# Four PSUM banks for the turned units of the absolute-difference head, and products three units behind

## What was changed

The turned units of this head go round four banks of PSUM, and the product of a unit is issued three units after its turning; before, it was two banks and two units. The other heads that use the function keep two and two. The wait ahead of a unit's turning names the unit that had that bank before, in this pair or the last.

```diff
--- before.py
+++ after.py
@@ -615,7 +615,9 @@
             kn_sb = a.sb("kn", [P, BANK], F32R)
             qn_sb = a.sb("qn", [P, R, 2, 2])
             root = a.sb("root", [P, R, 2])
-        t_ps = a.ps("t_ps", [P, 2, BANK])
+
+        TURNED, BEHIND = (4, 3) if l1 else (2, 2)
+        t_ps = a.ps("t_ps", [P, TURNED, BANK])
         o_ps = a.ps("o_ps", [P, 2, BANK])
         O_AT = QW
         v_in = a.pair("v_in")
@@ -819,15 +821,15 @@
 
                         pe.wait_ge(p_ready, PIECES * g + 2 * (c * KT * P // W + 1))
 
-                    if c < 2:
-
-                        pe.wait_ge(low_ready, len(SPLIT) * g + c + 1)
-                    else:
-                        wait_taken(g, c - 2)
+
+                    if c >= TURNED:
+                        wait_taken(g, c - TURNED)
+                    elif not (isinstance(k, int) and k == 0 and r == 0):
+                        wait_taken(g - 1, UNITS - TURNED + c)
                     for j in range(KT):
                         for t in range(2):
                             at = (c * KT + j) * P
-                            mm = pe.transpose(t_ps[:, c % 2, j * QW + t * P:j * QW + (t + 1) * P],
+                            mm = pe.transpose(t_ps[:, c % TURNED, j * QW + t * P:j * QW + (t + 1) * P],
                                               s_sb[:, r, t, at:at + P], ident[:, :])
                     mm.then_inc(t_ready, 1)
 
@@ -866,15 +868,15 @@
                 for c in range(UNITS):
                     if old:
                         turn(c)
-                    if old and c >= 2:
-                        times_v(c - 2)
+                    if old and c >= BEHIND:
+                        times_v(c - BEHIND)
                     if c % 2 == 0:
                         make_scores(c // 2)
                     if last and c == 3:
                         turn_back()
                 if old:
-                    times_v(UNITS - 2)
-                    times_v(UNITS - 1)
+                    for c in range(UNITS - BEHIND, UNITS):
+                        times_v(c)
 
             pairs(pe, body)
 
@@ -931,11 +933,11 @@
                     if c in BY_VECTOR:
                         dve.wait_ge(t_ready, R * UNITS + UNITS * g + c + 1)
                         dve.wait_ge(pv_done, UNITS * g + c + 1)
-                        dve.tensor_copy(t_sb[:, c % TB, 0, :], t_ps[:, c % 2, :]).then_inc(high_here, 1)
+                        dve.tensor_copy(t_sb[:, c % TB, 0, :], t_ps[:, c % TURNED, :]).then_inc(high_here, 1)
                         dve.wait_ge(high_here, len(BY_VECTOR) * g + BY_VECTOR.index(c) + 1)
                     else:
                         dve.wait_ge(high_ready, len(BY_SCALAR) * g + BY_SCALAR.index(c) + 1)
-                    dve.tensor_tensor(t_sb[:, c % TB, 1, :], t_ps[:, c % 2, :], t_sb.bitcast(F32)[:, c % TB, 0, :],
+                    dve.tensor_tensor(t_sb[:, c % TB, 1, :], t_ps[:, c % TURNED, :], t_sb.bitcast(F32)[:, c % TB, 0, :],
                                       ALU.subtract).then_inc(low_ready, 1)
 
                 def take_output():
@@ -990,7 +992,7 @@
                     act.wait_ge(pv_done, i + 1)
 
                     to = whole_sb[:, WHOLE.index(c) % 3, :] if c in WHOLE else t_sb[:, c % TB, 0, :]
-                    act.copy(to, t_ps[:, c % 2, :]).then_inc(high_ready, 1)
+                    act.copy(to, t_ps[:, c % TURNED, :]).then_inc(high_ready, 1)
 
                 def exponentiate(m):
                     k, r = mid
```

## The computation

```python
def _l1(q, k, v):                       # B=2, 4096 tokens, 64 wide
    d = jnp.sum(jnp.abs(q[:, :, None, :] - k[:, None, :, :]), axis=-1)
    return jnp.einsum('bnm,bme->bne', jax.nn.softmax(-d, axis=-1), v)
```

## Baseline

| what | value |
|---|---|
| time, median of 3 runs | 13763.69 us (13761.81 to 13766.22) |
| span of the profiled execution | 13763.3 us |
| stage of the change (its first load of scores to the first turned unit of the next stage, about) | 11446 to 12110 us |
| TensorE busy in 11600 to 11900 us, per 100 us | 91.4 |
| ScalarE busy, same stretch | 89.3 |
| VectorE busy, same stretch | 83.0 to 83.5 |
| granted TensorE clock, same stretch | 1.00 |
| DMA share, same stretch | 0.53 to 0.56 |

### Profiler output for the unedited kernel

One profiled execution on the slowest core, in us unless ns is written; L12 is line 12 of the kernel. 1 busy time (PEld: TensorE's weight loads), 2 busy tenths in 40 slices (PEclk: granted clock), 3 DMA queues, 4 the chain that ended last, 5 costly groups with the idle time before them and its releaser, 6 DMA issues. The chain is left out here.

```text
span 13763.3 us, 257138 instructions
## 1 busy us (share of the span) xinstructions
PE 12922.9 (94%) x97380; PEld 11648.7 (85%) x97380; DVE 11597.0 (84%) x13074; ACT 11256.6 (82%) x13047; POOL 8364.8 (61%) x5488
## 2 busy tenths in 40 slices
PE   8999879999999999999999999999999998989975
PEld 6878669999999999999999999999978766878863
DVE  3444679999999999999999999999978787878842
ACT  3323569999999999999999999999967677889931
POOL 0000279999999999999999999999800000000056
PEclk9999989999999999999999999999999999999977
DMA  3010442232232233233223223313200004510065
GB/s 105 16 34 16 142 135 79 75 92 89 67 92 89 67 90 94 67 87 95 67 86 95 79 72 98 93 55 101 64 29 26 29 28 181 219 35 25 6 213 178
DMA packets 1124554, 1138.76 MB, mean 83 GB/s; under 512 B 119520, under 2 KB 993056, under 8 KB 1115744
## 3 DMA queue, kind: packets, MB, share of 16 engines
q1 hardware_dynamic: 1054736, 901.72, 21.4%
q0 software_dynamic: 69456, 233.27, 5.5%
HBM read 726.23 MB, written 408.62 MB: 82 GB/s over the span
## 5 line engine op out<-in xcount | busy, mean ns | idle before, releaser
L1892 ACT ACTIVATE distances_diff<-distances_aq,distances_aks 128x1024 f32<-128x1024 f32 x7680 | 7998.2, 1140 | 168.3 <-DMA distances_aq<-rows 123.9
L1853 PE MATMUL distances_d_ps<-ident,distances_diff 128*128 128x128 f32 x61440 | 7218.8, 276 | 112.6 <-ACT distances_diff L1892 107.7
L1853 PEld LDWEIGHTS distances_d_ps<-ident,distances_diff 128*128 128x128 f32 x61440 | 6700.3, 141 | 565.2 <-ACT distances_diff L1892 508.3
L1812 POOL TENSOR_TENSOR distances_p_acc<-distances_p_acc,distances_p_max 128x1024 f32<-128x1024 f32 x2048 | 4887.7, 2387 | 71.7
L1908 DVE SCALAR_TENSOR_TENSOR distances_m_ps<-distances_bq,distances_dks,distances_m_ps 128x1024 f32<-128x1024 f32 x2560 | 3287.3, 1284 | 29.0 <-DMA distances_bq<-rows 26.7
L1908 DVE SCALAR_TENSOR_TENSOR distances_m_ps<-distances_fq,distances_dks,distances_m_ps 128x1024 f32<-128x1024 f32 x2560 | 3289.2, 1285 | 7.7 <-DMA distances_fq<-rows 3.9
L1807 POOL TENSOR_SCALAR distances_p_max<-distances_pq,distances_pks 128x1024 f32<-128x1024 f32 x2048 | 2280.2, 1119 | 3.9 <-DMA distances_pq<-rows 3.1
L747 POOL DMA_DIRECT2D attended<-l_o x64 | 45.6, 713 | 1523.0 <-DVE l_o L960 1450.7
L421 PE MATMUL attend_o_ps<-attend_v,attend_t 128*128 128x256 f32 x4096 | 957.6, 380 | 0.0
L379 POOL DMA_DIRECT2D t<-attend_o x64 | 34.6, 541 | 1316.4 <-DVE attend_o L505 1316.4
L421 PEld LDWEIGHTS attend_o_ps<-attend_v,attend_t 128*128 128x128 f32 x4096 | 748.9, 190 | 87.2
(11 more groups left out here) (258 smaller groups left out, 15995.3 us busy)
## 6 DMA issues: line engine op xcount, KB each, us to landing
dist<-distances_d SPq DMA_DIRECT2D x512, 512.0 KB, 3.6
distances_d<-dist SPq DMA_DIRECT2D x256, 512.0 KB, 5.4
l_s<-dist SPq DMA_DIRECT2D x32, 4096.0 KB, 12.1
distances_aq<-rows SPq DMA_DIRECT2D x80, 1536.0 KB, 15.7
distances_fq<-rows SPq DMA_DIRECT2D x32, 1536.0 KB, 9.0
distances_bq<-rows SPq DMA_DIRECT2D x32, 1536.0 KB, 10.7
parts<-project_sT POOLq DMA_DIRECT2D x32, 1152.0 KB, 5.7
distances_pq<-rows POOLq DMA_DIRECT2D x16, 1536.0 KB, 7.9
```

The source lines that it names most:

```text
L1812: pool.tensor_tensor(p_acc[:, u, :], p_acc[:, u, :], p_max[:, n % 3, :], ALU.add).then_inc(sum_done, 1)
L1853: mm = pe.matmul(d_ps[:, par, t * P:(t + 1) * P], src[:, t * P:(t + 1) * P], ident[:, :], is_transpose=True, start=start and t * P % BANK ...
L1892: act.activation(diff[:, (N_SCALAR * g + n) % TURN, :], aq_sb[:, n, :], ACT.Abs, bias=aks_sb[:, half, t, n:n + 1], scale=0.5).then_inc(abs ...
```

## Forecast, written ahead of the run

ScalarE was taken as nearest to setting the stage's pace, at 19.8 us a pair. Of its 1.0 us a pair waiting for turned units, 0.7 us x 32 = 22 us would go, giving 13741 us, range 13728 to 13760 us.

## Timing with the edit

About level: a run takes 0.25% less time than it did.

The changed kernel took 13730.17 us (median, 13721.59 to 13736.44), the kernel before, timed beside it, 13763.01 us (13755.67 to 13768.71): 32.8 us less, a ratio of 0.9975 with a 95% interval of 0.9968 to 0.9982.

The account below looks back on a forecast made before the run.

Parts of the forecast that it names:

- ScalarE's wait for the shift: Before a pair's first copies, ScalarE idles until VectorE's shift ends: 1.1 us a pair, which the change can't reach.
- TensorE stands still at the start of a pair: TensorE waits 1.44 us until unit 0 is subtracted and its bank free; four banks let it turn units 2 and 3 then.
- TensorE will stand about a us before the turning back: After unit 3, TensorE must turn back the last pair's output, which VectorE copies only behind its first minimum: about a us.
- unit 5 stays 0.33 us late: Behind TensorE's stand before the turning back, unit 5, already 0.33 us late for ScalarE, may stay late.
- Three products behind unit 15: Bunched products put the next pair's first turned unit after the shift: 1 us a pair slower, 13796 us; slower by over 0.2%: 0.05.
- The most that the change can give: ScalarE's recorded wait for turned units, 1.0 us a pair x 32 pairs = 32 us; about two thirds expected.
- "own work": ScalarE's time in a pair without its noted idle: 19.8 us less 2.1 us idle, 17.7 us.

## Afterwards

### Why the prediction came out as it did

Each pair of query tiles has 16 units, numbered from 0. The kernel got faster because TensorE no longer had to wait, at the start of each pair and once more within it, for VectorE to subtract a unit before it could turn the unit two further on. The wait that names an earlier unit is the cause. Four banks with the waits of two took 13761.65 us beside 13762.68 us of the kernel before; letting those waits go back to the unit that really held the bank brought 13735.74 us, with products in their old place. The third unit of distance of the products brought the remaining 5.6 us to 13730.17 us. That is small beside the 15 us between runs of one kernel, but the stage of the profiled executions agrees: 655.5 us became 646.8 us. With two banks the later products brought nothing (13774.49 us, the stage 9.7 us longer than before).

The prediction, 13741 us with 13728 to 13760 us, held the measured 13730.17 us close to its lower edge. It gave 0.65 to a change within 0.2% and 0.30 to a gain of over 0.2%; the measured gain was 0.25%, with 0.18% to 0.32% as its interval. Its mechanism was right in the main and its sum too small: 22 us forecast, 33 us measured. By its steps:

- **ScalarE's wait for the shift, 1.1 us a pair, stays.** Right: it was 1.16 us in a pair of the changed kernel.
- **TensorE stands still at the start of a pair (1.44 us by its weight loads, 1.20 us by its matmuls), which makes units late, and this goes.** Right, but not all of it: TensorE also stood 0.51 us before unit 12, until unit 10 was subtracted, and ScalarE then waited 0.33 us for unit 13. Both stands went: its idle time before turnings fell from 25.6 us to none in 300 us, and with the old waits on four banks it stayed at 25.5 us.
- **TensorE will stand about a us before the turning back, and unit 5 stays 0.33 us late.** Right in kind: TensorE stood 0.71 us there. But ScalarE's wait for unit 5 did not stay, it grew from 0.33 to 0.55 us. With the turning back two units later that wait went and the kernel took 13710.11 us.
- **Three products behind unit 15 could hold up the next pair's first unit.** It was the way to a slower kernel, at 13796 us, and it did not happen: ScalarE's wait at the start of a pair still ended with the shift.
- **The most that the change can give is the recorded wait for turned units, 1.0 us a pair or 32 us, of which two thirds (0.7 us) will come.** This term was mis-sized. The recorded wait fell by less than forecast, from 0.99 to 0.55 us a pair, but the stage got 1.04 us a pair shorter (680.1 to 646.8 us). The sum had left out what no idle column shows: a unit that TensorE delivers just in time costs ScalarE about 0.12 us beside one that lies ready, noted wait or not. From start to start in the two timelines, the copies of units 3 and 13 came 0.45 us sooner each (0.47 in place of 0.91 or 0.92 us behind the copy ahead), of which the idle column had 0.33, and those of units 9 and 11 0.12 us each, of which it had nothing; unit 5 came 0.23 us later. Together that is 0.9 us a pair. ScalarE's "own work", the time without noted idle, shows the same: 17.7 us a pair before, (300 - 32.4) us over 15.1 pairs, became (300 - 27.6) / 15.88 = 17.2 us with the same instructions.

That the number fell into the range is in part luck. The later unit 5, 0.23 us a pair or some 7 us in all, was not foreseen either, and cancelled part of the gain that the sum had left out; and the measured gain reached the prediction's own ceiling of 32 us, which its range went past by only some 4 us. That the late units were worth more than this ceiling is shown by the kernel with the later turning back: 13762.68 - 13710.11 = 52.6 us, 1.64 us a pair, with no work taken out.

The Trainium skill, Perfetto Trace Analysis, section DVE / Act Engine Instruction, says that the profiler's window runs from the start of execution to the acknowledged write, and that the next instruction may begin to fetch its operands when the one ahead has finished executing. The trace of the changed kernel agrees: copies of 0.57 to 0.60 us started 0.47 us apart when their units lay ready.

The Trainium skill, Perfetto Trace Analysis, section Matmuls, advises rotating independent matmul groups through different PSUM banks so that the taking of one overlaps the next. Here four banks in place of two, with the waits left as they were, gave a ratio of 1.0; the gain came with the waits.

### What to carry to other kernels

A further buffer is worth what its wait lets the producer do early: look for the hole in which the producer stands still, and count what it can run ahead there. An engine's busy time is not its floor; compare the distance from start to start where its input lay ready with the distance where it came just in time, and price the change by that. When one wait goes, look for the next fixed point in the same queue. Here it was the turning back of the last pair's output: moved from behind unit 3 to behind unit 5, it brought another 20 us (13730.17 to 13710.11 us).

### What the runs showed that was not expected

ScalarE's recorded durations grew while its pace did not fall: the split copies had a mean of 583 ns before, 594 ns after the change and 627 ns with the later turning back, yet the pairs took 19.83, 18.90 and 18.11 us. Pace alone does not do it: with four banks, their own waits and products two behind, a pair took about 19.1 us and the mean was 582 ns. With the later turning back, where only the first copy of a pair carries a noted wait, the recorded copies grew along one pair from 0.58 us (at 11700.41 us) to 0.68 us (at 11713.42 us), and the next pair began with 0.59 us again, after ScalarE's wait of 1.22 us. So the longer windows came with rows of copies that followed each other without a wait. Why they lengthen was not tried.
